# A reciprocal taken between two block transpositions, and block-diagonal latents' keys in the first attention

## The diff under test

In layer 1 the reciprocal of 128x256 becomes three instructions: a transposition of 32x32 blocks out of PSUM, a reciprocal of the one column in 32 that differs (128x8), and a transposition back from that column spread by 32. In the first attention the latents' keys get 64 columns for each sequence of the tile (256 key columns instead of 192); the columns of the other sequence are masked by the same product that masks the context's keys. So the latents' values are projected with the queries and keys in one product, copied in one copy, and multiplied once for each head over both sequences.

```diff
-NK0 = M + S
+NK0 = 2 * M
...
-                    nc.scalar.activation(pT0[s][:, 0:2 * P], T3_ps[:, 0:2 * P], ID)
-                    nc.scalar.activation(pT0[s][0:S, 2 * P:4 * P], T3_ps[0:S, 2 * P:4 * P], ID).then_inc(a_pTs, 1)
+                    nc.scalar.activation(pT0[s], T3_ps[:, :], ID).then_inc(a_pTs, 1)
...
-                    v.tensor_copy(qkl[c % 4][:, 0:256], QL_ps[:, 0:256])
-                    v.tensor_copy(qkl[c % 4][0:S, 256:512], QL_ps[0:S, 256:512]).then_inc(a_raw, 1)
+                    v.tensor_copy(qkl[c % 4][:, 0:384], QL_ps[:, 0:384]).then_inc(a_raw, 1)
...
-                    v.reciprocal(rd4[:, :], O_ps[:, 4 * S:8 * S]).then_inc(d_rden, 1)
-                    dve.wait_ge(d_rden, u - 1)
+                    v.transpose(den4[:, :], O_ps[:, 4 * S:8 * S]).then_inc(d_rden, 1)
+                    dve.wait_ge(d_rden, 3 * u - 5)
+                    v.reciprocal(rden8[:, :], den4[:, 0::32]).then_inc(d_rden, 1)
+                    dve.wait_ge(d_rden, 3 * u - 4)
+                    v.transpose(rd4[:, :], spread(rden8[:, :], 32)).then_inc(d_rden, 1)
+                    dve.wait_ge(d_rden, 3 * u - 3)
...
                     for h in range(2):
-                        nc.tensor.transpose(T3_ps[:, h * P:(h + 1) * P], p0[s][:, h, 0:M], ident_ap)
-                        ins = nc.tensor.transpose(T3_ps[0:S, (2 + h) * P:(3 + h) * P], p0[s][:, h, M:NK0], ident_ap)
+                        for i in range(2):
+                            ins = nc.tensor.transpose(T3_ps[:, (2 * i + h) * P:(2 * i + h + 1) * P],
+                                                      p0[s][:, h, i * M:(i + 1) * M], ident_ap)
...
-                        mm(S0_ps[:, h, 0:M], sel2_sb[:, :], mneg[:, bass.ds((u - 3) * M, M)], start=True,
+                        mm(S0_ps[:, h, 0:NK0], sel2_sb[:, :], mneg[:, bass.ds(u - 3, 1), :], start=True,
                            stop=False, skip_group_check=True)
...
-                            ins = mm(S0_ps[tok, h, M:NK0], qT0[q][d, tok], kT0[q][d, tok],
+                            ins = mm(S0_ps[tok, h, M + b * S:M + (b + 1) * S], qT0[q][d, tok], kT0[q][d, tok],
                                      start=False, stop=True, skip_group_check=True)
...
                     for h in range(2):
-                        d = slice(h * HD0, (h + 1) * HD0)
-                        for b in range(2):
-                            tok = slice(b * S, (b + 1) * S)
-                            mm(OY_ps[d, tok], kvc[c % 4][:, b, P + h * HD0:P + (h + 1) * HD0],
-                               pT0[s][:, h * P + b * S:h * P + (b + 1) * S], start=True, stop=False)
-                            ins = mm(OY_ps[d, tok], qkl[c % 4][0:S, 256 + b * P + h * HD0:256 + b * P + (h + 1) * HD0],
-                                     pT0[s][0:S, (2 + h) * P + b * S:(2 + h) * P + (b + 1) * S], start=False, stop=True)
+                        mm(OY_ps[h * HD0:(h + 1) * HD0, 0:P], qkl[c % 4][:, 256 + h * HD0:256 + (h + 1) * HD0],
+                           pT0[s][:, (2 + h) * P:(3 + h) * P], start=True, stop=False, skip_group_check=True)
+                    for b in range(2):
+                        for h in range(2):
+                            ins = mm(OY_ps[h * HD0:(h + 1) * HD0, b * S:(b + 1) * S],
+                                     kvc[c % 4][:, b, P + h * HD0:P + (h + 1) * HD0],
+                                     pT0[s][:, h * P + b * S:h * P + (b + 1) * S], start=False, stop=True,
+                                     skip_group_check=True)
                     ins.then_inc(a_oT, 1)
...
-                    mm(QL_ps[:, 0:256], lnT[s], wqkv0[:, 0:256], start=True, stop=True)
-                    for b in range(2):
-                        ins = mm(QL_ps[0:S, 256 + b * P:256 + (b + 1) * P], lnT[s][:, b * S:(b + 1) * S],
-                                 wqkv0[:, 256:384], start=True, stop=True)
-                    ins.then_inc(a_proj, 1)
+                    mm(QL_ps[:, 0:384], lnT[s], wqkv0[:, :], start=True, stop=True).then_inc(a_proj, 1)
```

More of the change, by code:

```diff
@@ L106, in perceiver_kernel @@
         mask_sb = sb("mask_sb", [2, TILES * M], U8)
-        mneg = sb("mneg", [2, TILES * M], BF16)
+        mneg = sb("mneg", [2, TILES, NK0], BF16)
         wkv0 = sb("wkv0", [CC, 2 * C])
@@ L224, in perceiver_kernel @@
         rd4 = sb("rd4", [P, 4 * S])
+        den4 = sb("den4", [P, 4 * S])
+        rden8 = sb("rden8", [P, 8])
         on4 = pairs("on4", [P, 4, P])
@@ L796, in dve_tile_besides @@
                 if c == 0:
-                    v.tensor_scalar(mneg[:, :], mask_sb[:, :], -1.0, -NEG, ADD, MUL).then_inc(mask_ready, 1)
+                    v.tensor_scalar(mneg[:, :, 0:M], mask_sb[:, :].rearrange("p (t k) -> p t k", k=M), -1.0, -NEG, ADD, MUL)
+                    v.tensor_scalar(mneg[:, :, M:NK0], sel2_sb[:, :].unsqueeze(1).to_broadcast([2, TILES, P]), -1.0, -NEG,
+                                    ADD, MUL).then_inc(mask_ready, 1)
                     v.tensor_scalar(bq4s[:, :], col(BQ4), SC4, None, MUL).then_inc(d_bq, 1)
```

## The program it belongs to

```python
# layer 0: context x (128 keys a sequence) and latents (64 tokens, keys too), 2 heads of 64
kv = concatenate([xn @ Wkv.T, ln @ Wlkv.T], axis=1)      # 128 + 64 keys
attn = einsum('bhid,bhjd->bhij', rms(q) * 64 ** -0.5, rms(k))
attn = where(full_mask, attn, -max)                      # context keys may be masked, latents' never
out = einsum('bhij,bhjd->bhid', softmax(attn), v) @ Wo.T + bo
...
# layer 1: cross-attention (128 keys), then attention with a global token (65 keys), 16 heads of 8
att = softmax(einsum('bhqd,bhkd->bhqk', Q, K) * scale)
out = einsum('bhqk,bhkd->bhqd', att, V) @ Wo + bo
```

## Baseline

| what | value |
| --- | --- |
| median of 3 runs | 1373.69 us |
| the profiled execution, its own time | 1373.81 us |
| its span | 1372.0 us |
| granted TensorE clock, mean of the span | 0.951 |
| busy, share of the span: PE, DVE, ACT, POOL | 89%, 75%, 44%, 23% |
| chain that ended last, by engine | PE 59%, DVE 29%, issue 5% |
| chain, by line | L954 8%, L943 6%, L946 4%, L1310 4%, L1301 3%, L1321 3%, L1140 2%, L1142 2%, L1152 2% |
| first attention: two neighbouring starts of L1152 in the chain | 106.81 and 113.54 us, so 6.73 us a slot |
| layer 1's cross-attention: two neighbouring starts of L954 | 649.09 and 654.02 us, so 4.93 us a slot |
| layer 1's self-attention: starts of L1301, every second slot | 850.73 and 858.69 us, so 3.98 us a slot |

### Profiler output for the unedited kernel

How to read it: one execution, slowest core, us unless ns; L and a number is a source line. 1 busy time by engine, 2 the same in 40 slices (tenths; PEclk the granted TensorE clock), 3 DMA queues, 4 the chain that set the end, 5 groups by cost and what they waited for, 6 DMA issues and landing times.

```text
span 1372.0 us, 30836 instructions
## 1 busy us (share of the span) xinstructions
PE 1224.4 (89%) x11111; PEld 939.9 (69%) x11111; DVE 1028.9 (75%) x2226; ACT 605.6 (44%) x1339; POOL 313.3 (23%) x427
## 2 busy tenths in 40 slices
PE   2699999887799888888888999999977999999998
PEld 1477777665467666666665666777656888888887
DVE  6677776578444899999999999999976555555555
ACT  1255554434231555555555555555533333333322
POOL 3655555341002222222223232222220000000000
PEclk9599999978799999999999999999995999999999
DMA  9000000000000000000000000000000000000000
GB/s 304 7 2 0 0 0 0 1 1 1 0 0 0 13 13 9 11 9 11 9 11 4 2 1 0 0 0 0 0 2 0 1 8 8 8 8 8 8 8 8
DMA packets 9569, 16.33 MB, mean 12 GB/s; under 512 B 2166, under 2 KB 6822, under 8 KB 9136
## 3 DMA queue, kind: packets, MB, share of 16 engines
q1 hardware_dynamic: 9520, 15.68, 3.5%
HBM read 13.58 MB, written 2.10 MB: 11 GB/s over the span
## 4 chain that ended last, share of the span: by engine, by line
PE 59%; DVE 29%; issue 5%; ACT 2%; POOL 2%; DVEq 1%; DMA 0%; ACTq 0%; SPq 0%; POOLq 0%
DVE rd L954 8%; PE quad L1401 8%; DVE sm L943 6%; PE bank L1392 4%; PE bank L1394 4%; PE bank L1310 4%; PE bank L1393 4%; DVE probs L946 4%; PE bank L1301 3%; PE bank L1321 3%; PE quad L1249 3%; PE bank L1140 2%; PE bank L1142 2%; PE quad L1152 2%; PE bank L1324 2%
## 5 line engine op out<-in xcount | busy, mean ns | idle before, releaser
L954 DVE RECIPROCAL rd<-bank 128x256 f32<-128x256 f32 x128 | 224.2, 1752 | 11.6 <-PE bank L1324 11.5
L634 ACT ACTIVATE probsT<-bank 128x512 f32<-128x512 f32 (+1 forms) x256 | 152.2, 596 | 132.1 <-PE bank L1310 132.1
L1035 DVE SCALAR_TENSOR_TENSOR probs<-bank,cols_sb,probs 128x512 f32<-128x512 f32 x128 | 96.1, 751 | 140.2 <-ACT probs L672 140.2
L672 ACT ACTIVATE probs<-bank,cols_sb 128x512 f32<-128x512 f32 x128 | 87.9, 687 | 198.7 <-PE bank L1394 198.7
L1310 PE MATMUL bank<-id_sb,probs 128*128 128x128 f32 (+1 forms) x1024 | 136.8, 277 | 14.7 <-ACT probs L629 13.8
L1401 PEld LDWEIGHTS quad<-wdown,probs 128*128 128x128 f32 x1024 | 134.2, 191 | 11.6 <-DVE probs L1035 0.9
L1401 PE MATMUL quad<-wdown,probs 128*128 128x128 f32 x1024 | 135.0, 275 | 0.7 <-DVE probs L1035 0.7
L946 DVE TENSOR_TENSOR probs<-quad,sm 128x512 f32<-128x512 f32 (+1 forms) x256 | 131.4, 555 | 4.4
L1310 PEld LDWEIGHTS bank<-id_sb,probs 128*128 128x128 f32 (+1 forms) x1024 | 113.3, 140 | 27.3 <-issue 19.0
L496 POOL TENSOR_TENSOR big<-xT,hm_sb 128x256 f32<-128x256 f32 x128 | 75.7, 613 | 230.5 <-ACT xT L621 112.8
L943 DVE TENSOR_REDUCE sm<-quad 128x8 f32<-128x1024 f32 (+1 forms) x128 | 121.8, 951 | 7.4 <-PE quad L1282 6.7
(11 more groups left out here) (226 smaller groups left out, 2294.0 us busy)
## 6 DMA issues: line engine op xcount, KB each, us to landing
ctx_sb<-in_ctx SPq DMA_DIRECT2D x4, 768.0 KB, 9.0
ctxT_s<-in_ctxT SPq DMA_DIRECT2D x32, 96.0 KB, 1.9
x_sb<-in_x SPq DMA_DIRECT2D x4, 512.0 KB, 7.2
out<-x_sb SPq DMA_DIRECT2D x8, 256.0 KB, 2.0
wgu<-in_w_gate SPq DMA_DIRECT2D x1, 1024.0 KB
wgu<-in_w_up SPq DMA_DIRECT2D x1, 1024.0 KB
wdown<-in_w_down SPq DMA_DIRECT2D x1, 1024.0 KB
wqkv<-in_w_qkv SPq DMA_DIRECT2D x3, 192.0 KB
```

Source lines behind the costliest of these rows:

```text
L634: nc.scalar.activation(probsT[1 - b][0:keys, 4 * half:4 * half + 4, :], T_ps[half][0:keys, :].rearrange("p (h q) -> p h q", q=P), ID).then ...
L954: v.reciprocal(rd4[:, :], O_ps[:, 4 * S:8 * S]).then_inc(d_rden, 1)
```

## Measured

The edit saved 5.1% of the run time.

The kernel after takes 1303.82 us (median of 4 runs, 1303.05 to 1304.88) against 1374.29 us for the kernel before beside it (4 runs, 1373.37 to 1376.14): 70.5 us less. The ratio is 0.9486, 95% interval 0.947 to 0.9503. The profiled execution took 1304.14 us; its span is 1302.3 us, the granted TensorE clock 0.959.

What follows compares the result with a forecast made beforehand. The prediction took a PE-DVE loop to bound the first attention, DVE then PE the cross-attention, PE the self-attention. Gains of 28, 31 and at most 2 us sum to 61 us: 1313 us; it predicted 1314 us, 8 in 10 between 1288 and 1340.

Steps and rivals of the forecast that it cites:

- the first attention: First attention: 1.1 us shed from each 6.73 us slot's loop, 0.9 us taken for 32 tiles: 28 us less.
- the cross-attention: Layer 1's cross-attention: DVE 0.65 us less of 4.93, PE takes over at about 4.45 us a slot; 31 us over 64 slots.
- the products of values: First attention: 16 instructions at 0.13 us each, 2.05 us, become twelve, about 1.55 us: 0.5 us less a slot.
- The projections and the copy: First attention: separate latents' projections go, joint product grows, 0.45 us less; second copy goes, first widens, 0.15 us less.
- Whether the loop passes it on: First attention: of 1.1 us, DVE's other work (about 5.1 us a slot) and PE's longer mask product leave 0.9 us.
- The self-attention: Layer 1's self-attention: PE busy 97.58 of 100 us, DVE's relief off the path; 2 us at most from PE's short waits.
- The other side: Layer 1: block transposition as slow as the reciprocal, 1.75 us; kernel near 1630 us; chance of slower by over 0.2%: 0.04.

## Looking back

### Why the prediction was right, and where it was off

The forecast was 1314 us, with 1288 to 1340 us as the range; measured were 1303.8 us, 70.5 us less than before. It got the direction and the stages right. It gave too little to the first attention (28 us for a measured 46.5) and too much to the cross-attention (31 for 22); the two errors point opposite ways, and that the total came within some 10 us is in part luck.

**The main cause.** Two gains in separate stages add up. The reciprocal between two block transpositions alone brought 27.6 us: that kernel took 1347.5 us. The rest, 43 us by the times and 46.5 us by the traces, comes from the first attention, where a slot fell from 6.73 to 5.02 us; some 2 us of the 46.5 may be a lower clock in the one profiled execution before. Most of the first attention's gain comes from the small products of probabilities and values, which took 2.05 us a slot and take 0.60. Reordering them in the kernel before, with every product the same but the heads alternating and fewer changes of height, brought 29.7 us (1345.5 us beside 1375.2).

**The mis-sized term: the products of values.** The prediction held the cost of an instruction at 0.13 us, read from the old trace, and counted 12 in place of 16: 1.55 us in place of 2.05. They took 0.60 us. The 0.13 us was no price of an instruction. About half of it was the price of changing the contraction height between 128 and 64 rows, which the old order did seven times between its products. With three changes instead the same 16 instructions took 1.49 us, so 0.14 us a change and about 1.0 us for seven. The block-diagonal latents' values make every product 128 rows tall: eight such products in the old order took 0.90 us. The Trainium skill (TensorEngine Tiling (Array Packing), Key Properties) says that changing the tiling mode drains TensorE, and 128 and 64 rows are two of its modes (Available Configurations). The runs agree in that a change costs time, 0.14 us, for which the page has no size; whether it is a drain they do not show. The rest of the 1.45 us, somewhat over 0.4, comes from the heads standing side by side, with 0.03 us for fewer instructions. Products that write different halves of the output's partitions start 0.006 us apart and overlap (0.87 us head by head, 0.60 us alternating).

**The projections and the copy: right.** One joint projection in place of separate ones for the latents' values was to save 0.45 us and saved 0.45 (2.07 to 1.62 us); one copy in place of two was to save 0.15 us and saved 0.21.

**Whether the loop passes it on: right in kind.** The forecast took 0.9 of 1.1 us, since DVE's other work, which it put at about 5.1 us a slot, would give some back. That left PE's loop as the pace, at 5.8 us a slot. DVE's busy time before was in fact 4.93 us a slot (29.29 of 40 us), the copies included. As the products shrank more than forecast, PE and the copy shed 2.1 us in the loop, 1.7 us arrived, and the slot ended on DVE's work at 5.02 us, with DVE 97% busy. There more time on PE costs nothing: with the heads one after the other (0.27 us more on PE) or with eight products again the kernel took 1302.0 and 1303.8 us. The forecast's 0.9 us a slot made 28 us over 32 slots; the measured 1.7 us hold for 23 steps from slot to slot, 39 us, and the ends of the stage give 7.4 us more.

**The cross-attention: the mechanism right, the gain too large.** The three instructions in place of the reciprocal were put at 1.1 us and take 1.10 us (0.447, 0.203, 0.446) in place of 1.75. PE was to take over at 4.45 us a slot, and the slot is 4.51. But 31 us were forecast and 22 came. The 4.93 us from which the forecast started was one slot of a cycle of four whose mean is 4.89, so 0.38 us a slot went and not 0.48; and the first and last slots gain less. The 0.06 us by which 4.51 exceeds 4.45 is waiting: PE is busy 4.13 us a slot (91.61 of 100 us), so it waits 0.38 us, where the forecast allowed 0.25. Its largest wait is for ScalarE's exponential (6.1 us in 100). That DVE no longer sets the pace is shown: with the second transposition taken away too, 0.45 us of DVE's slot, the slot stayed at 4.51 us.

**The self-attention: right.** PE was 97.6% busy before and is so after; 3.98 us a slot in both. DVE's 0.65 us was off the path. The forecast gave this stage 2 us at most; it lost 3, in the slots at its ends.

**The other side.** The risk named was that a block transposition of four-byte elements takes as long as the reciprocal, 1.75 us, with the kernel near 1630 us. It takes 0.45 us, near the 0.42 us of a multiplication of the same shape. The 1630 us was too high by its own working: two transpositions and a small reciprocal would be 1.95 us more on DVE. In the self-attention DVE was busy 3.75 us a slot (94.23 of 100 us), so the slot would have become 5.7 us, 1.7 us more and not 2.5, and the kernel would have ended near 1580 us, an estimate.

### What to carry to other kernels

A mean time of an instruction, read from an old trace, prices the order it stood in as much as the instruction: before scaling it by a count, compare it with instructions of the same size in another neighbourhood. Small products are to be ordered so that the contraction height changes as seldom as possible and neighbours write different partitions; zero padding to one height can be cheaper than the change. When work is taken from the engine that sets the pace, the engine with the next larger load gives the new pace, with its own waits on top (here PE, 4.13 us of work in a slot of 4.51), and work taken from an engine that doesn't set it brings nothing. A slot is read as a mean over a whole cycle, and multiplied by the slots that run at that pace.

### What the runs showed of the hardware

- A change of contraction height between 128 and 64 rows cost 0.14 us on TensorE at the full clock, for products of 64x64 outputs: the next two instructions start 0.150 and 0.106 us after the one before them, where they start 0.058 us apart at one height.
- Products whose outputs lie in different halves of the partitions started 0.006 to 0.007 us apart; 12 instructions took 0.60 us so and 0.87 us head by head.
- VectorE's reciprocal took 1752 ns for 128x256 and 203 ns for 128x8, the first out of PSUM, the second in SBUF: 6.2 ns for each further element of a partition. A transposition of 32x32 blocks of 128x256 four-byte elements took 447 ns out of PSUM and 446 ns from a column spread by a stride of nothing in SBUF.
- The same early stage ran at a granted clock of 0.50 in one profiled execution and 1.00 in another, between 60 and 70 us, in two kernels that differ only in layer 1; it moved the stage by 0.7 us, and none of the verdicts rests on it. What set the level there stays open.
